# Where a layer's projection weights are split into two halves of a sum

### What is the reference?

```python
def attn_layer(x, Wqkv, qs, ksc, Wo):
    qkv = x @ Wqkv                      # 128 x 3072 weights, new in each layer
    q, k, v = jnp.split(qkv, 3, -1)     # 16 heads of 64 each
    q, k = l2norm(q) * qs, l2norm(k) * ksc
    ...                                 # rotary tables times scale, on q and on k
    out = local_attention(q, k, v)      # windows of 32 tokens and the window before
    return out @ Wo
for i in range(DEPTH):                  # 6
    x = attn_layer(shift_tokens(x), Wqkv[i], q_scale[i], k_scale[i], Wo[i]) + x
    x = ffn_layer(shift_tokens(x), ln_g[i], ln_b[i], W1[i], b1[i], W2[i], b2[i]) + x
```

### What was edited?

The split leaves DVE. ACT copies `stage` to `wh` (`split_high`), POOL subtracts (`split_low`), both in six parts of 512 columns. Three parts of a new layer are made in the last body of the old layer (`following`), three in the first body of the new one (`first`). `PARTS` sets which columns a part has: those of raw 0 and 1, of raw 2 and 3, of raw 4 and 5, of raw 6 and 7, and of the two halves of v. To place them, ACT and POOL walk the bodies with `walk_layers`, which takes the first and the last body of each layer out of the inner loop. PE waits for a part ahead of every second `raw`, ahead of `values(n, l, 0)` and ahead of `values(a, l, 2)`. In `scale_rotation` each of the two multiplications now counts `rot_ready` up and is waited for. In the first layer ACT and POOL make all six parts at the start of body 0.

```diff
-        CONSTS, FFN_PARTS, WPARTS, VMOVES = 3, 3, 3, 3
+        CONSTS, FFN_PARTS, WPARTS, VMOVES = 3, 3, 6, 3
+        PARTS = (0, 2, 1, 3, 4, 5)
...
+        def walk_layers(eng, step):
+            step(0, 0, True, False, False, False, first=0)
+            step(1, 1, True, True, False, False)
+            step(2, 2, True, True, True, False)
+            with eng.Fori(3, B - 1) as b:
+                step(b, b, True, True, True, True)
+            step(B - 1, B - 1, True, True, True, True, following=1)
+            with eng.Fori(1, DEPTH - 1) as l:
+                step(l * B, 0, True, True, True, True, first=l)
+                with eng.Fori(1, B - 1) as b:
+                    step(l * B + b, b, True, True, True, True)
+                step(l * B + B - 1, B - 1, True, True, True, True, following=l + 1)
+            step(LAST - B, 0, True, True, True, True, first=DEPTH - 1)
+            with eng.Fori(1, B) as b:
+                step(LAST - B + b, b, True, True, True, True)
...
+            def split_low(l, k):
+                at = slice(UW * PARTS[k], UW * PARTS[k] + UW)
+                pool.wait_ge(w_high, l * WPARTS + k + 1)
+                nc.gpsimd.tensor_tensor(wl[:, at], stage[:, at], wh[:, at].bitcast(F32), ALU.subtract).then_inc(w_low, 1)
...
+            def split_high(l, k):
+                if k == 0:
+                    act.wait_ge(w_loaded, 16 * (l + 1))
+                if not isinstance(l, int) or l > 0:
+                    if k < 4:
+                        act.wait_ge(raw_ready, l * B * NUN - NUN + 2 * k + 2)
+                    else:
+                        act.wait_ge(v_ready, l * B * NV - NV + 2 * (k - 4) + 2)
+                at = slice(UW * PARTS[k], UW * PARTS[k] + UW)
+                nc.scalar.activation(wh[:, at], stage[:, at], ACT.Copy).then_inc(w_high, 1)
...
-                if u in (0, 2):
+                if u % 2 == 0:
                     pe.wait_ge(w_low, WPARTS * l + 1 + u // 2)
...
-                    pe.wait_ge(w_low, WPARTS * l + 3)
+                    pe.wait_ge(w_low, WPARTS * l + 5)
+                if j == 2:
+                    pe.wait_ge(w_low, WPARTS * layer_of(n) + 6)
```

More of the change, by code:

```diff
@@ L736, in layers_begun, with layer_of @@
             return (n + B - 1) // B
+        def layer_of(n):
+            return n // B
+        def walk_layers(eng, step):
[13 more added lines that the diff above has]
+                step(LAST - B + b, b, True, True, True, True)
+            step(LAST, 0, False, True, True, True)
+            step(LAST + 1, 1, False, False, True, True)
+            step(LAST + 2, 2, False, False, False, True)
         def walk(eng, top, step):
@@ L849, in top, with step @@
                 pass
-            def step(n, b, F, A, C, E):
+            def step(n, b, F, A, C, E, first=None, following=None):
+                later = first is not None and not (isinstance(first, int) and first == 0)
                 if F:
                     prepare(n, b)
+                if isinstance(first, int) and first == 0:
+                    pool.wait_ge(xs_ready, 1)
+                    for k in range(WPARTS):
+                        split_low(0, k)
                 if A:
@@ L872, in step @@
                     add_turned(n, 4)
+                if later:
+                    for k in range(3, WPARTS):
+                        split_low(first, k)
+                if following is not None:
+                    for k in range(3):
+                        split_low(following, k)
+                if F:
                     add_turned(n, 5)
@@ L875, in step @@
                     add_turned(n, 7)
-            walk(pool, top, step)
+            walk_layers(pool, step)
         @block.scalar
@@ L947, in gelu, with step @@
                 nc.scalar.activation(gl[:, j % 2, :], tb[:, j % 2, 0:T], ACT.Gelu, bias=fpar[:, 3 + FC + j:4 + FC + j]).then_inc(gelu_ready, 1)
-            def step(n, b, F, A, C, E):
+            def step(n, b, F, A, C, E, first=None, following=None):
                 a, t, r = n - 1, n - 2, n - 3
+                if isinstance(first, int) and first == 0:
+                    for k in range(WPARTS):
+                        split_high(0, k)
+                later = first is not None and not (isinstance(first, int) and first == 0)
                 bt = (b + B - 2) % B
@@ L984, in step @@
                     align(t, bt)
+                if later:
+                    split_high(first, 3)
                 if A:
@@ L1001, in step @@
                     copy_pT(a, 1)
+                if later:
+                    split_high(first, 4)
+                    split_high(first, 5)
+                if following is not None:
+                    for k in range(3):
+                        split_high(following, k)
+                if A:
                     probs(a, 2)
@@ L1015, in step @@
                     copy_values(n, 1)
-            walk(act, top, step)
+            walk_layers(act, step)
             act.wait_ge(fdev_ready, 1)
@@ L1031, in _, with scale_rotation @@
             step_a, step_e = Steps(dve, a_step), Steps(dve, e_step)
[L1033 to L1049, removed]
+            def scale_rotation(l, k):
+                if k == 0:
+                    dve.wait_ge(const_in, 16 * CONSTS)
+                nc.vector.tensor_tensor(
+                    rots[:, k, :, :, :].rearrange("p i c d -> p (i c) d"), rotb[:, k, :, :, :].rearrange("p i c d -> p (i c) d"),
+                    qks[:, bass.ds(l, 1), k, :].to_broadcast([P, 2 * TT, HD]), ALU.mult).then_inc(rot_ready, 1)
+                if k == 0:
+                    dve.wait_ge(wmask_ready, 1)
+                wait_apart(dve, cleared, rot_ready, 2 * l + k + 1)
             def rotate(n, u):
@@ L1129, in step @@
                 if first is not None:
-                    dve.wait_ge(w_loaded, 16 * (first + 1))
-                    split(first, 0)
-                    scale_rotation(first)
+                    scale_rotation(first, 0)
+                    scale_rotation(first, 1)
                 if F:
@@ L1140, in step @@
                     sum_squares(n, 0)
-                if first is not None:
-                    split(first, 1)
-                    split(first, 2)
                 if F:
```

### What does the profiler show before the change?

The page is one execution under the profiler, slowest core; times in us unless marked ns, Lnnn a source line. Parts: engine busy times, 40 slices in busy tenths (PEclk is TensorE's granted clock), DMA queues, the critical chain, the costliest instruction groups (busy, mean ns, idle before and its releaser), DMA issues. The chain is left out here.

```text
span 2216.7 us, 84129 instructions
## 1 busy us (share of the span) xinstructions
PE 1950.6 (88%) x33353; PEld 1557.0 (70%) x33353; DVE 1793.8 (81%) x3277; ACT 1307.3 (59%) x2449; POOL 1072.7 (48%) x1387
## 2 busy tenths in 40 slices
PE   4888842889989999989999899998999998999993
PEld 3555531577877888868888688787788886888872
DVE  6898866778887888888888788888888888888864
ACT  3677641456656566646666556665656664656651
POOL 3000001656565566556556556556556655656630
PEclk8788785999999999999999999999999999999997
DMA  1000001201002011002011011010201100101100
GB/s 64 13 25 22 30 33 37 62 22 30 21 25 65 28 34 29 21 17 71 28 34 34 17 55 44 20 31 17 71 28 34 32 18 17 43 28 34 34 18 19
DMA packets 27854, 72.20 MB, mean 33 GB/s; under 512 B 7139, under 2 KB 12686, under 8 KB 27022
## 3 DMA queue, kind: packets, MB, share of 16 engines
q1 hardware_dynamic: 25726, 70.29, 10.5%
q10 hardware_dynamic: 2064, 1.05, 0.2%
HBM read 21.22 MB, written 5.37 MB: 12 GB/s over the span
## 5 line engine op out<-in xcount | busy, mean ns | idle before, releaser
L1059 DVE TENSOR_TENSOR cs<-rawb,rots 128x1024 f32<-128x1024 f32 x384 | 464.0, 1219 | 119.8 <-ACT sq L888 116.1
L836 POOL TENSOR_TENSOR part<-cs 128x256 f32<-128x256 f32 x384 | 280.7, 731 | 548.4 <-DVE cs L1059 532.8
L845 POOL TENSOR_TENSOR part<-part,nrm 128x512 f32<-128x512 f32 x384 | 401.5, 1071 | 68.4 <-DVE nrm L102 68.4
L888 ACT ACTIVATE sq<-rawb 128x512 f32<-128x512 f32 x384 | 229.0, 596 | 235.4 <-PE rawb L1228 229.1
L837 POOL TENSOR_TENSOR part<-cs 128x256 f32<-128x256 f32 x384 | 280.7, 731 | 0.0
L1226 PE MATMUL rawb<-wh,xh 128*128 128x512 f32 x384 | 190.2, 495 | 92.1 <-DVE wl L1039 52.0
L909 ACT ACTIVATE pr<-pr 128x512 f32<-128x512 f32 x192 | 121.2, 631 | 190.3 <-DVE pr L1085 190.3
L1250 PE MATMUL wide<-idf,part 128*128 128x128 f32 x1536 | 228.4, 277 | 5.6 <-POOL part L845 4.9
L1063 DVE TENSOR_REDUCE nrm<-sq 128x16 f32<-128x1024 f32 x192 | 228.1, 1208 | 0.0
L1284 PEld LDWEIGHTS wide<-V,pT 64*32 64x32 f32 x12288 | 187.5, 106 | 56.6 <-issue 56.6
L1284 PE MATMUL wide<-V,pT 64*32 64x65 f32 x12288 | 215.5, 218 | 9.6 <-issue 4.8
(11 more groups left out here) (208 smaller groups left out, 4046.3 us busy)
## 6 DMA issues: line engine op xcount, KB each, us to landing
V<-V SPq DMA_DIRECT2D x96, 390.0 KB, 4.0
stage<-w_qkv_dram SPq DMA_DIRECT2D x6, 1536.0 KB, 8.7
V<-V SPq DMA_DIRECT2D x48, 130.0 KB, 3.5
scratch<-g_osb SPq DMA_DIRECT2D x8, 512.0 KB, 2.6
wo<-w_o_dram SPq DMA_DIRECT2D x6, 512.0 KB, 9.1
w<-w_dram SPq DMA_DIRECT2D x6, 384.0 KB, 3.1
w<-w_dram SPq DMA_DIRECT2D x6, 192.0 KB, 2.9
g_oc<-scratch SPq DMA_DIRECT2D x32, 32.0 KB
```

The lines of the kernel that those rows point to most:

```text
L836: nc.gpsimd.tensor_tensor(dst[:, :, 0, :], c[:, :, 0, :], s[:, :, 1, :], ALU.add)
L845: nc.gpsimd.tensor_tensor(p3, p3, nrm[:, 2, UH * u:UH * u + UH].unsqueeze(2).to_broadcast([P, UH, HD]), ALU.mult).then_inc(scaled, 1)
L888: nc.scalar.activation(sq[:, u % RING, :], rawb[:, u % 2, :], ACT.Square).then_inc(squared, 1)
L1059: nc.vector.tensor_tensor(dst, src, tab, ALU.mult).then_inc(turned, 1)
```

### How long did it take before?

| | us |
|---|---|
| median of three executions | 2226.67 |
| lowest and highest of them | 2226.47, 2230.18 |
| the profiled execution, its own time | 2218.38 |
| the profiled execution, span of its trace | 2216.7 |

### What happened to the run time?

Run time went down by 2.6%.

The changed kernel takes **2169.89 us** in the median of four executions (2159.1 to 2173.7); the kernel before took 2226.57 beside it (four, 2223.93 to 2230.18). The ratio is 0.974, with a 95% interval of 0.970 to 0.978. The forecast was 2170.5.

A forecast was written before the change was run, and what follows sets the result against it. The prediction saw 66.0 us lost at five layer changes, where DVE's split delays rotate(n, 0) and idles PE: 66.0 - 11 + 2.7 - 1.5 = 56.2 saved, so 2226.67 - 56.2 = 2170.5 us, range 2160 to 2187 (80%).

The forecast's parts named there:

- Term one, what stays on DVE: Start of a new layer: table multiplications on DVE plus ACT's 0.3 cost 2.2 us a change, 11 for five.
- The 0.87 to be absorbed by DVE's waits for `tb`: Behind the late rotate(n, 0), DVE's waits of 0.60 and 0.27 us for PE eat that much of its 2.8 us delay.
- the 0.3 for ACT's copy: At a change of layer, the sixth copy, ahead of table load and first probs, makes ACT 0.3 us late.
- Term two, first passes through new code: ACT and POOL pass three new stretches of code for a first time: 1.5 us taken, ends 0 and 4.8.
- The first layer: Body 0: PE's first product 1.3 us later, DVE freed of 4.0 ahead of rotate(0, 1); gain 2.7, ends 0 and 4.
- ACT's copies: Between copy_pT(a, 1) and probs(a, 2): three copies of 0.60 to 0.63 us, 1.9 together, hidden in a 3.27 us wait.
- POOL's subtractions: Between add_turned(n, 4) and add_turned(n, 5): three of 1.28 to 1.59 us, 3.8 to 4.8 together, hidden in 6.1 us.
- The clock did not fall: First rival: the clock still falls at changes of layer, PE's extra 3.2 us stay, 16 for five; 2186.5 us; 7%.
- Code fetched in every layer: Second rival: ACT and POOL fetch their three-body loop code again each layer, 30 us come back; 2201 us; 8%.
- POOL's subtraction as the bound: Third rival: contention stretches subtractions until add_turned(n, 5) is late; slower from 3.9 us each, 2250 us at 4.7; 3%.
- Parts that come no earlier: Fourth rival: PE still waits ahead of raw(n, l, 0) because part 0 is held back; time as before; 2%.
- The base: Whole kernel: the median lies 8.3 us above the profiled execution (2218.38), and the saving was taken as equal for both.

The follow-up runs named there:

- e4: Changed kernel with rotary table scaling left out in every layer but the first; median 2161.39 us, ratio 0.970 to the kernel before.
- e3: Changed kernel, but ACT and POOL make all six parts in the new layer's first body; median 2181.57 us, layers 1808.8 us.
- e5: Changed kernel with scale_rotation moved from DVE to POOL, at the end of the old layer's last body; median 2168.91 us, ratio 0.974 to before.
- e0: Changed kernel run once more without an edit; median 2167.0 us, ratio 0.975 to the kernel before, layers 1793.6 us.
- e7: Changed kernel with each POOL subtraction from layer 1 on made twice, first into an unused tile; 2167.96 us (one execution), layers 1796.4 us.
- e9: Changed kernel, but from layer 1 on DVE makes the six parts, spread over three places in each body; median 2199.54 us, ratio 0.989 to before.
- e1: Kernel before with only ACT's and POOL's walk changed to walk_layers, the split staying on DVE; median 2226.11 us, ratio 1.000.
- e2: Changed kernel, but from layer 1 on DVE makes the six parts, three together ahead of rotate(n, 5); median 2208.4 us, ratio 0.992 to before.

### Where the prediction was right, and where not

**The mechanism and the sum.** The forecast of 56.2 saved stands against 58.2 in the layers and 56.7 between the medians. PE's wait for `wl`, the lower clock and the two later parts are gone, and the bodies inside a layer kept their 35.3 (35.33 each from body 17 to 22), so that PE's added waits cost nothing. But the agreement at the changes of layer (54.9 gained, 53.5 forecast) is in part luck: two terms were off in opposite directions, by 3.8 and 2.4 us over the five changes.

**Term one, what stays on DVE, was too high:** 2.2 us for a change, measured 1.45. Three of its parts were mis-sized. The multiplications took 0.67 and 0.97, not 1.26 each, so that the rotation starts 3.05 after the roots (954.23 - 951.18) instead of 3.8; the prediction had the rule by which the first would be shorter, with a rotation 0.7 earlier, and counted the row of before instead. Here the rule was the better guide. The 0.87 to be absorbed by DVE's waits for `tb` were nearer 0.6: both waits did vanish (rows at 955.37 and 955.70), but `xn` behind them is 0.83 where it is 0.45 inside a layer, with POOL's `apply_norms` beside it. And the 0.3 for ACT's copy was nothing (e4).

**Term two, first passes through new code, was too low:** 1.5, measured 3.9. The first change costs 3.86, 2.4 more than a middle one; the last 2.25, 0.8 more; and body 9 is 35.99, 0.65 above a body inside a layer. The step that failed took these for one pass of ACT or POOL through three new stretches. Neither engine has idle time put down to issue in these bodies; the rows name three other things (timelines of ACT in bodies 7 and 15, of PE in body 8 of the changed kernel and of the kernel before, of DVE in body 9):

```profile
634.46 1.28 ACT L1001 ACT_TABLE_LOAD   x1 [1.18 <-PE tb L1396]
...
920.41 1.28 ACT L1001 ACT_TABLE_LOAD   x1
...
688.08 0.33 PE L1341 MATMUL wide<-V,pT 64*32 64x65 f32 x9 [0.92 <-issue]
...
688.18 0.31 PE L1284 MATMUL wide<-V,pT 64*32 64x65 f32 x6 [1.00 <-issue]
...
707.14 1.18 DVE L1169 TENSOR_SCALAR xn<-t,fpar 128x256 f32<-128x256 f32 x1
```

Bodies 7 and 40 are the two full bodies that `walk_layers` writes out outside its loops, and they are 1.0 and 0.9 us longer than the same bodies of the middle layers. In both, ACT's table load ahead of the first `gelu` starts only after a wait for PE's `tb` (1.18 and 2.37 us of idle time), so that its 1.28 us come on top; in the looped bodies from 3 to 47 it stands ahead of that wait. Every kernel here that walks with `walk_layers` shows this in bodies 7 and 40, and the kernel before in neither. Why the load is placed so, no run shows.

Body 8 is 1.4 longer than body 16, and there PE pauses on issue, as it did in the kernel before at the same place. The DMA view lists five packets of instructions on queue q8 in this body, in both kernels. So this looks like a first pass through code, but an old one, and PE's: the prediction saw that the first change was 1.6 dearer and still counted this among the 66.0 to be won. Body 9 is longer by `xn`, 1.18 us instead of 0.45, beside POOL's `apply_norms` (703.12 to 708.17), which is the contention of e3 and e5 and no code either.

e4 agrees: without any scaling its bodies 7 and 8 are 1.0 and 1.4 longer than their like, its last change costs 1.8 more than a middle one (the late table load, and `xn` at 1.29), and its body 9, where `xn` is short, has no excess.

**The first layer** gave 3.1 for 2.7. `rotate(0, 0)` starts 1.9 us later after the first load than before (1.3 counted), and `rotate(0, 1)` follows it 4.0 sooner (4.0 counted). In the other kernels with this first layer the stretch to body 7 takes 248.3 to 251.5 us, so the close fit of the sum is partly luck.

**The prices of the new work** were right: **ACT's copies** 0.62 for the assumed 0.60 to 0.63; **POOL's subtractions** 1.28 as in the earlier trace rows, with no contention.

**The rivals.** The clock did not fall: 1.00 in the windows above and in every body from 2 on, in e0, e4, e5 and e7 too. This rival was nearer than the pause's length made it look, though: in e3 and e9 the clock fell at changes of layer with no pause over 1.95. Code fetched in every layer is refuted by e1. POOL's subtraction as the bound is refuted by the 2.37 us of idle time behind it and by e7. Parts that come no earlier are refuted by PE's wait.

**The base.** The step from the profiled execution to the median took the saving to be the same in both. It holds for the medians (56.7), but not for the two profiled executions (44.7): single ones differ by up to 14 us in the stage ahead of the layers, so the 2162.2 that the prediction names against the profiled execution was no figure to compare a single profile with.

### To carry to other kernels

Before weighing a saving of a few per cent, cut the span at the stage that was changed: layers that repeat within 0.5 us were hidden in totals that spread by 14. When work is moved to POOL, choose its place by what DVE does beside it: next to instructions with a PSUM input it cost next to nothing even when doubled, next to small ones with two SBUF inputs it made each as long as a whole subtraction. When bodies are taken out of a loop, compare their rows with those of the loop: here a table load changed sides with a wait. When a wait of PE goes, look at the granted clock behind it, since part of the wait's price stands there and not in the wait.

### What was not expected of the hardware?

One kernel, unchanged, spent 365.0 us ahead of its first load for the layers in one profile and 378.8 in the other. Up to 240 us the windows agree, then the granted clock differs (the changed kernel, then e0; the window from 240 to 320 us):

```profile
0.00:240.00 240.00, 187.88 (x1158) 120.46 (x1160) 197.41 (x585) 149.03 (x317) 25.47 (x30) 0.80 0.09 32
240.00:320.00 80.00, 67.19 (x441) 45.28 (x443) 60.03 (x203) 46.81 (x107) 1.46 (x2) 0.61 0.07 23
```

```profile
0.00:240.00 240.00, 188.28 (x1161) 120.40 (x1162) 197.18 (x585) 149.20 (x318) 25.89 (x30) 0.80 0.10 32
240.00:320.00 80.00, 57.13 (x477) 38.24 (x476) 62.94 (x211) 48.78 (x112) 2.57 (x3) 0.82 0.09 31
```

At 0.61 PE is busy for 67.2 us with 441 products, at 0.82 for 57.1 with 477. This is a stage in which PE waits often, and whether it is granted the upper level (2.4 GHz) there changes from one execution to the next. Why, no run here shows.

Nor does the length of a pause alone decide the clock behind it. Behind 5.50 us and 3.13 (e2) the products took 0.63; behind 1.95 (e3) they took 0.39 at once; behind 1.38 (e9) one took 0.63 again. The same pause goes both ways within one kernel: 1.38 in e9, with a granted clock of 0.96 in body 15 and 1.00 in body 23, and 3.13 in e2, with 0.88 in body 15 and 1.00 in body 7. Something besides the pause's length counts, and these runs do not separate what.
